# Bias of a projection: added by one-row products on TensorE, with ScalarE instead of VectorE taking the projection out of PSUM

## The diff under test

Each of the two products of a pair leaves its accumulation open, and a second product adds to its first 128 columns: one row of ones (128 columns) as weights, and one row of `bias_all` as the moving data, taken from row 0 and from row 64. ScalarE copies the first 128 columns to `xl32` ahead of the 64 that it kept already. VectorE's `evict` and its places in `finish` and ahead of the first layer are gone.

```diff
 # TensorE, project, for each pair j
                     for a in range(2):
                         half = slice(a * D, a * D + D)
-                        nc.tensor.matmul(ps_y[j % 2][a], hT[half, j % 2, :], wcat[half, :], start=True, stop=True).then_inc(y_ready, 1)
+                        nc.tensor.matmul(ps_y[j % 2][a], hT[half, j % 2, :], wcat[half, :], start=True, stop=False, **ONE)
+                    for a in range(2):
+                        row = slice(a * D, a * D + 1)
+                        nc.tensor.matmul(ps_y[j % 2][a][:, 0:HF], k["ones"][row, :], bias_all[row, :], start=False, stop=True, **ONE).then_inc(y_ready, 1)
...
 # ScalarE, keep
-                act.wait_ge(xl_ready, l * PAIRS + j + 1)
+                act.wait_ge(y_ready, l * (2 * PAIRS) + 2 * (j + 1))
+                if j >= 4:
+                    act.wait_ge(stored[j % 4], l * stores_in(j % 4) + j // 4 * 16)
+                nc.scalar.activation(xl32[:, j % 4, 0, :], ps_y[j % 2][0][:, 0:HF], ACT.Copy)
+                nc.scalar.activation(xl32[:, j % 4, 1, :], ps_y[j % 2][1][:, 0:HF], ACT.Copy).then_inc(xl_ready, 1)
...
 # VectorE
-            def evict(l, j):
-                dve.wait_ge(y_ready, l * (2 * PAIRS) + 2 * (j + 1))
-                if j >= 4:
-                    dve.wait_ge(stored[j % 4], l * stores_in(j % 4) + j // 4 * 16)
-                nc.vector.tensor_tensor(xl32[:, j % 4, 0, :], ps_y[j % 2][0][:, 0:HF], bias_all[:, :], ALU.add)
-                nc.vector.tensor_tensor(xl32[:, j % 4, 1, :], ps_y[j % 2][1][:, 0:HF], bias_all[:, :], ALU.add).then_inc(xl_ready, 1)
...
 # VectorE, finish: every evict_next() is gone, and the loop is one turn shorter
-                for c in range(PARTS + 2):
+                for c in range(PARTS + 1):
...
 # VectorE, ahead of the first layer
-            for j in range(PAIRS):
-                evict(0, j)
```

More of the change, by code:

```diff
@@ L1218, in finish @@
                         summed = count
-                        evict_next()
-                        evict_next()
                     if c < PARTS:
@@ L1224, in finish @@
                         added = count
-                        evict_next()
-                        evict_next()
                     if 1 <= c <= PARTS:
                         heads(c - 1, summed)
-                        evict_next()
                     if c < PARTS:
                         negative(c, added)
-                    while left:
-                        evict_next()
             def layer(l):
```

## The computation

```python
def _gat_layer(x, src, dst, W, b, a, Wr):      # D = F = 64, H = 2, three layers
    xl = (x @ W + b).reshape(-1, H, F)
    s = leaky_relu(xl[dst] + xl[src], 0.2)
    logits = einsum('ehf,hf->eh', s, a)
    ...                                        # softmax over the edges of each dst
    out = segment_sum(xl[src] * alpha[:, :, None], dst, num_segments=N)
    out = elu(out + (x @ Wr)[:, None, :])
    return out.mean(axis=1)
...
x = layernorm(x + three_gat_layers(x, ...))
x = layernorm(x + relational_layer(x, ...))
```

## The kernel as it stood

| what | before |
|---|---|
| median of 3 runs | 8675.19 us |
| the profiled execution's own time | 8675.55 us |
| its span in the profile | 8673.7 us |
| TensorE products busy | 6264.4 us (72%) |
| VectorE busy | 5753.6 us (66%) |
| ScalarE busy | 2991.9 us (34%) |
| GpSimd busy | 5925.3 us (68%) |
| one projection product (L915), 588 records | median 603 ns |
| one VectorE eviction (L1165), 147 records | median 291 ns |

### One profiled run, no edit

The page is one execution under the profiler, slowest core; times in us unless marked ns, Lnnn a source line. Parts: engine busy times, 40 slices in busy tenths (PEclk is TensorE's granted clock), DMA queues, the critical chain, the costliest instruction groups (busy, mean ns, idle before and its releaser), DMA issues. The chain is left out here.

```text
span 8673.7 us, 215878 instructions
## 1 busy us (share of the span) xinstructions
PE 6264.4 (72%) x46667; PEld 5311.4 (61%) x46668; DVE 5753.6 (66%) x19904; ACT 2991.9 (34%) x10076; POOL 5925.3 (68%) x6280
## 2 busy tenths in 40 slices
PE   4888888889688888888778888888866334444443
PEld 2677777777467777777656777777753333333332
DVE  4777788888677778888867777778874333333334
ACT  1444444444344444444344444444444000000000
POOL 1777777776277777777447777777732777777775
PEclk6999999999699999999879999999987555555555
DMA  3444444443244444444234444444435111111111
GB/s 104 109 110 111 112 113 114 114 116 105 71 110 110 113 112 113 114 114 115 79 96 109 111 112 113 113 114 115 116 105 212 27 27 27 27 27 27 27 27 33
DMA packets 1049569, 807.51 MB, mean 93 GB/s; under 512 B 236049, under 2 KB 935134, under 8 KB 1048274
## 3 DMA queue, kind: packets, MB, share of 16 engines
q0 software_dynamic: 200704, 360.13, 17.4%
q1 hardware_dynamic: 831806, 428.89, 17.2%
q10 hardware_dynamic: 15764, 4.80, 0.2%
HBM read 713.91 MB, written 79.13 MB: 91 GB/s over the span
## 5 line engine op out<-in xcount | busy, mean ns | idle before, releaser
L883 POOL DMA_INDIRECT ring<-table,index x4692 | 4433.7, 945 | 1836.2 <-issue 1787.1
L1596 POOL DMA_INDIRECT room<-rel_table,index x1564 | 1475.7, 944 | 694.9 <-issue 393.7
L1708 PE MATMUL bank<-room 128*128 x3328 | 816.8, 427 | 1152.2 <-POOLq L1586 1058.9
L1277 DVE TENSOR_TENSOR acc<-acc,bank 128x130 f32 x4992 | 1416.8, 284 | 265.3 <-PE bank L976 42.5
L976 PE MATMUL bank<-msg,ring 128*128 128x130 f32 x9984 | 1464.6, 287 | 55.7 <-DVE acc L1277 47.9
L1708 PEld LDWEIGHTS bank<-room 128*128 128x128 f32 x3328 | 740.7, 327 | 1228.9 <-issue 1228.9
L1082 ACT ACTIVATE xs<-ring 128x128 f32 x4992 | 1131.0, 298 | 1043.3 <-POOLq L873 877.9
L1123 ACT ACTIVATE zl<-bank 128x512 f32<-128x512 f32 x1248 | 745.1, 597 | 1779.0 <-PE bank L946 1730.8
L959 PE MATMUL bank<-zl,slide 128*32 128x128 f32 x9984 | 1347.4, 279 | 0.0
L946 PE MATMUL bank<-hotT,xlw 128*128 128x128 f32 x9984 | 1347.4, 279 | 0.0
L976 PEld LDWEIGHTS bank<-msg,ring 128*128 128x128 f32 x9984 | 1253.4, 193 | 95.6 <-DVE acc L1277 66.5
(11 more groups left out here) (217 smaller groups left out, 4003.6 us busy)
## 6 DMA issues: line engine op xcount, KB each, us to landing
xlw<-table SPq DMA_DIRECT2D x4992, 64.0 KB
ring<-table,index POOLq DMA_INDIRECT x4692
rel_table<-prod SPq DMA_DIRECT2D x98, 512.0 KB, 3.5
room<-rel_table,index POOLq DMA_INDIRECT x1564
table<-xl SPq DMA_DIRECT2D x147, 128.0 KB, 1.8
mask_in<-masks SPq DMA_DIRECT2D x624, 24.1 KB
link_in<-chains SPq DMA_DIRECT2D x312, 0.5 KB
masks<-mask SPq DMA_DIRECT2D x1, 2509.0 KB
```

Source lines behind the costliest of these rows:

```text
L883: nc.gpsimd.indirect_dma_start(tiles[:, q % RING * GROUP + s, :], None, table, bass.IndirectOffsetOnAxis(ap=index[:, q * GROUP + s:q * GRO ...
L1277: nc.vector.tensor_tensor(a, a, ps_s[s // 2][:, s % 2, :, :].rearrange("p h f -> p (h f)"), ALU.add).then_inc(acc_done, 1)
L1596: nc.gpsimd.indirect_dma_start(rows[:, q % RING * GROUP + s, :], None, rel_table, bass.IndirectOffsetOnAxis(ap=index[:, q * GROUP + s:q * ...
L1708: done = nc.tensor.matmul(ps_s[i % 4][:, s, :], hot[:, i, s, :], rows[:, bass.ds(ats[s], 1), :].rearrange("p a f -> p (a f)"), start=True, ...
```

## Measured

Run time went up by 1.0%.

The changed kernel takes 8763.69 us (median of 4 runs, 8761.74 to 8767.14) where the kernel before, run beside it, takes 8676.13 us: 87.6 us more, a ratio of 1.0100 with a 95% interval of 1.0084 to 1.0116.

The account below looks back on a forecast made before the run. The kernel stands still for three projections, TensorE being the limit in the first; 21 us there plus 17 us in each of two boundaries makes 55 us more, so 8730 us, range 8700 to 8785.

Parts of the forecast that it names:

- products that don't overlap at all: Case for the added one-row products in all three projections: without any overlap the kernel takes about 8800 us.
- TensorE is the limit of the turn: First projection: TensorE sets the repeated turn of 1.35 us, and VectorE waits for it 0.86 us in each.
- a longer projection lengthens the kernel one for one: Three projections: GpSimd starts no gather of the next layer until the table's last rows are stored, so added time counts fully.
- The cost of the one-row products: Per pair in a projection: four instructions of 128 columns, 0.92 us in sequence, about 0.43 us with overlap.
- My account of the columns: One-row products priced by columns: about 0.23 us per 128-column product, scaled by column count, then reduced for overlap.
- The first projection: Projection before the first layer: 49 turns at 0.43 us more each, 21 us added.
- off the path: First projection: VectorE's two evictions per turn, which move to ScalarE, do not set the turn's length.
- A boundary: Projection between two layers, two in all: 83 us before, about 17 us more after the change.
- ScalarE's pair of 1.9 us operations: Boundaries: ScalarE's long exponentials and clears, 1.9 us each, hold up the next transposed block and remain.
- The other side that I named: One-row products cost only 0.2 us and boundary waits vanish: about 8670 us; faster 0.05, within 0.2% 0.11.

## Afterwards

### Why the prediction had the direction right and the products too cheap

**The main cause.** The kernel became slower by 87.6 us because each of the 147 turns of a projection has two more products on TensorE, the engine that already set the turn, and they take 0.72 us there. With only the products added, and VectorE evicting as before, the kernel lost 91.0 us; with only the eviction moved to ScalarE and no bias added, it gained 12 us; both together lose 87.6 us. The turn shows the same: 1.35 us before, 1.34 with the move alone, 2.07 with the products, with or without the move.

**The forecast.** I had put each of the three projections at 21, 17 and 17 us more, 55 in all, so 8730 us with a range of 8700 to 8785. The measured 8763.69 us lies in the range, but 34 us above the point: the direction and the place of the loss were right, and the one price in the sum was too low. The range held because its top reached most of the way to the 8800 us that I gave for products that don't overlap at all.

**TensorE is the limit of the turn, and a longer projection lengthens the kernel one for one: right.** VectorE waited 0.86 us for TensorE in each turn before, ScalarE waits 1.23 us after. The three projections grew by 29.2, 26.4 and 26.5 us, together 82.1 of the 86.2 us of span, and the layers between them moved by about 1 us or less.

**The cost of the one-row products: this step failed.** I put them at 0.43 us per turn, because the two halves of the rows overlap and the new products sit on rows 0 and 64. They took 0.72 to 0.73. Two things were wrong with the term. First, 0.43 does not follow from its own figures. Four 192-column products took 0.94 us where I had reckoned 1.38 without overlap; that ratio of 0.68, applied to 0.92 us for four of 128 columns, gives 0.63. With 0.63 the sum would have come to some 31 + 2 x 27 = 85 us, close to the measured 87.6, but still with the number of rows at no cost. And that is the second fault: I took it that one row overlaps as 64 rows do. When the bias was multiplied on 64 rows, with the same columns and at the same clock of 0.50, the turn was 1.77 us, which is 1.35 + 0.42; that this is nearly my 0.43 is chance, since the working doesn't give 0.43. With one row the group starts 0.95 us after the products ahead of it, just as the full transpose does, and with 64 rows it starts 0.80 us after them and its weights are loaded 0.49 us after them. So about 0.30 us of the 0.72 comes from taking one row instead of 64, half of it before the group starts and half within it. The Trainium skill, TensorEngine Tiling (Array Packing), in Key Properties, says that a change of the tiling mode, not just of the tile, drains TensorE; this case fits that, with 2.07 against 1.77 us per turn, if a product on one row counts as another mode than one on 64 rows, which no run here shows by itself.

**My account of the columns: wrong in its form.** I took the cost from columns (four instructions of 128). With 64 columns instead of 128 the group went only from 0.72 to 0.62 us. By that slope, an estimate, some 0.5 us of the 0.72 is not columns; how the part that is not columns divides between loading weights, issue and draining wasn't taken apart and stays open.

**The first projection: +21 predicted, +29.2 measured.** 49 turns x 0.72 = 35 us. Of that some 6.5 us come back at the start. In the kernel before VectorE began with a clear of 10.8 us, and its first eviction had to wait for it, so TensorE stood still for 5 us in the third turn; this line is from the timeline of the kernel before:

```profile
123.42 1.01 PE L915 MATMUL bank<-wcat,hT 64*128 64x192 f32 x4 [4.98 <-ACT hT L1030]
```

With ScalarE evicting that wait is gone, and the first transpose also starts 1.5 us earlier (113.3 instead of 114.8): 35 - 5 - 1.5 = 28.5, near the 29.2. The 1.5 us are not the change's doing as far as is known: that transpose waits for a DMA in either kernel, and with the move alone it starts at 115.0. I had called VectorE's evictions off the path; in the steady turn they are, at the start they weren't. With only the move made, the first gather comes 5.0 us earlier; with only the products added, a wait of 3.8 us stays in the third turn and the first gather comes 33.5 us later.

**A boundary: +17 predicted, +26.4 measured.** The error is the same term: 35 us of products instead of 21. The waits give back some 9 us, more than the 4 that I counted (21 - 17). The waits in the two traces' last boundaries (engine, line, what it waited for: us in total, times, longest) say where most of it is; the first fence is the kernel before, the second the changed one:

```profile
PE bank L915 <- ACT hT L1032: 18.9, 11, 3.0
```

```profile
PE bank L915 <- ACT hT L1035: 11.5, 6, 2.5
```

TensorE's products waited 18.9 us for the transposed block before and 11.5 after. What stays comes mostly behind ScalarE's pair of 1.9 us operations, as I had it: in the changed kernel the pair that starts at 4426.29 ends at 4430.04, and the products wait 2.1 us for the transposed block until 4430.27. With the products alone, and VectorE's evictions in place, a boundary took 110.5 us and the same waits 12.5 us, so it is mainly the longer turn that hides them, and the move adds about 1 us to that. By the traces the move gains 5.0 us at the first gather and 3.6 or 3.7 in each boundary on the old turn, but only 4.3 and about 1 on the new one, 12 against 6 us: the two parts don't simply add. The medians can't show this, since the 91.0 and the 87.6 us are each known to some 15 us only.

**The other side that I named** (products that hide in the gaps around the transposes, about 8670 us) didn't happen: the one-row group starts as late behind the products as the full transpose did before, and then pushes the transpose back by its whole 0.72 us.

### What to carry to other kernels

Before giving TensorE a small product to save another engine an addition, see which engine's wait ends last in that loop; here, in the first projection, VectorE had 0.86 us to spare in each turn and TensorE none. Price a small product by the time until the next instruction on TensorE starts, not by its rows or columns: one row of 128 columns cost as much as it did mainly for what isn't columns. For products that should overlap with their neighbours, try the same number of rows as the neighbours take: padding the bias to 64 rows saved 0.30 us per turn at the same clock against using one row.

### What was not expected of the hardware

At the same granted clock of 0.50, products on 64 rows were cheaper than products on one row: 0.42 us more per turn against 0.72, with the same number of columns and instructions.

The 64-row form also brought the higher clock. In the first projection of the kernel with the bias on 64 rows, in the one execution that was profiled, the granted clock went from 0.50 to 1.00 at about 137 us, after TensorE had run turns of transpose, products and bias products without a gap in its records since 114 us, and a turn fell from 1.77 to 1.01 us. In the changed kernel TensorE's records are just as full (72.00 of 72.00 us from 115 to 187 us), with one-row products in them, and the clock stayed at 0.50 throughout. So a full busy column in the profile does not tell that the higher level will be granted. With the higher clock, the kernel with 64 rows took 8697.25 us against 8691.65 for the kernel before, almost all of the loss gone. What in the 64-row products raises the clock was not tried.
